# Output projection in four tiles, and the output's norm and store carried into the next chunk, in a selective-scan audio tower

**Profile.** One profiled execution on the slowest core, in us unless ns is written; L12 is line 12 of the kernel. 1 busy time (PEld: TensorE's weight loads), 2 busy tenths in 40 slices (PEclk: granted clock), 3 DMA queues, 4 the chain that ended last, 5 costly groups with the idle time before them and its releaser, 6 DMA issues.

```text
span 3229.9 us, 53223 instructions
## 1 busy us (share of the span) xinstructions
PE 2884.6 (89%) x18304; PEld 2191.4 (68%) x18304; DVE 3018.6 (93%) x2473; ACT 2990.8 (93%) x5626; POOL 2935.6 (91%) x1817
## 2 busy tenths in 40 slices
PE   7999889899899998998898889988998999899986
PEld 4676676666766766766667667666676676676765
DVE  5999999999999999999999999999999999999998
ACT  6999999999999999999999999999999999999995
POOL 4899999999999999999999999999999999999996
PEclk8999999999999999999999999999999999999998
DMA  3323232223223232232233232322322322223221
GB/s 90 95 78 98 93 97 92 87 83 99 92 88 95 79 99 92 92 92 89 87 93 97 86 92 84 98 92 91 93 80 94 94 93 91 92 79 98 88 87 58
DMA packets 102212, 290.52 MB, mean 90 GB/s; under 512 B 11376, under 2 KB 36155, under 8 KB 101947
## 3 DMA queue, kind: packets, MB, share of 16 engines
q1 hardware_dynamic: 101947, 287.12, 28.2%
HBM read 276.84 MB, written 10.24 MB: 89 GB/s over the span
## 4 chain that ended last, share of the span: by engine, by line
PE 46%; DVE 20%; issue 16%; ACT 13%; POOL 6%; DVEq 0%; DMA 0%; POOLq 0%; SPq 0%; ACTq 0%
PE y_ps L348 13%; DVE hc L986 9%; PE g_ps L348 8%; DVE g_ps L973 7%; ACT da L726 5%; PE m_ps L390 4%; PE m_ps L450 3%; POOL hc L874 3%; ACT w L670 3%; PE m_ps L427 3%; PE m_ps L397 3%; PE m_ps L404 3%; PE g_ps L488 2%; PE g_ps L489 2%; PE m_ps L348 2%
## 5 line engine op out<-in xcount | busy, mean ns | idle before, releaser
L874 POOL TENSOR_TENSOR hc<-hc,c_all 128x1000 f32<-128x1000 f32 x1022 | 2345.6, 2312 | 219.9 <-DVE hc L986 212.1
L986 DVE TENSOR_TENSOR_SCAN hc<-da,g_ps 128x1000 f32<-128x1000 f32 x1024 | 2245.7, 2227 | 107.0 <-PE g_ps L348 37.6
L726 ACT ACTIVATE da<-delta,a_neg 128x498 f32<-128x498 f32 x2048 | 1325.4, 699 | 5.7 <-DVE hc L986 4.9
L348 PEld LDWEIGHTS y_ps<-ident,hc 128*125 128x125 f32 x8192 | 1026.2, 191 | 242.8 <-issue 217.3
L348 PE MATMUL y_ps<-ident,hc 128*125 128x128 f32 x8192 | 1091.0, 277 | 6.1 <-POOL hc L874 6.1
L670 ACT ACTIVATE w<-ut,bt 125x256 f32<-125x256 f32 x2048 | 892.3, 497 | 0.5 <-issue 0.2
L348 PE MATMUL g_ps<-ident,w 125*128 125x125 f32 x4096 | 554.8, 280 | 249.5 <-DVE hc L986 219.9
L973 DVE TENSOR_TENSOR g_ps<-u,g_ps 128x1000 f32<-128x1000 f32 x512 | 609.2, 1190 | 80.9 <-PE g_ps L489 64.6
L348 PEld LDWEIGHTS g_ps<-ident,w 125*128 125x128 f32 x4096 | 458.0, 144 | 300.6 <-DVE hc L986 267.5
L381 PE MATMUL m_ps<-zt,convw 128*128 128x500 f32 x1024 | 474.4, 585 | 1.1 <-DVE a_neg L1017 1.1
L381 PEld LDWEIGHTS m_ps<-zt,convw 128*128 128x128 f32 x1024 | 189.5, 190 | 152.9 <-issue 123.1
(11 more groups left out here) (76 smaller groups left out, 2135.3 us busy)
## 6 DMA issues: line engine op xcount, KB each, us to landing
c_all<-c_rows SPq DMA_DIRECT2D x512, 500.0 KB, 3.6
xin<-x_t SPq DMA_DIRECT2D x32, 375.0 KB, 7.2
out<-out_sb SPq DMA_DIRECT2D x31, 250.0 KB
c_rows<-dbl SPq DMA_DIRECT2D x64, 31.2 KB, 1.6
c_all<-f_conv_w SPq DMA_DIRECT2D x1, 512.0 KB
c_all<-b_conv_w SPq DMA_DIRECT2D x1, 512.0 KB
out<-out_sb SPq DMA_DIRECT2D x2, 125.0 KB
hc<-f_in_w SPq DMA_DIRECT2D x1, 128.0 KB
```

What stands on the lines that cost most here:

```text
L348: return pe.matmul(dst, src, ident[0:rows, 0:rows], start=first, stop=last, is_transpose=True, skip_group_check=True)
L726: op = act.activation(states(da[n % RING])[j].rearrange("p (s t) -> p s t", s=SC)[:, :, 1:T], steps, ACT.Exp, scale=a_neg[:, p % 2, db, 2 ...
L874: pool.tensor_tensor(hc, hc, c_all[:, pair % CRING].rearrange("p n t -> p (n t)"), ALU.mult).then_inc(hc_ready, 1)
L986: dve.tensor_tensor_scan(h[n % HRING][:], da[n % RING][:], across(g_ps[n % 2]), 0.0, ALU.mult, ALU.add).then_inc(scanned, 1)
```

**Timings so far.**

| | before |
|---|---|
| median of 3 runs | 3231.66 us (3229.02 to 3232.15) |
| profiled execution, its own time | 3231.94 us |
| its span | 3229.9 us |
| VectorE busy | 3018.6 us (93%) |
| ScalarE busy | 2990.8 us (93%) |
| GpSimd busy | 2935.6 us (91%) |
| TensorE busy (matmul) | 2884.6 us (89%) |
| chain that ended last, by engine | PE 46%, DVE 20%, issue 16%, ACT 13%, POOL 6% |

**Computes.**

```python
z   = norm(h0)                                   # h0 = tokens @ W + b
# for each direction (the backward one on reversed time):
xc  = silu(conv4(z @ Win_x) + conv_b); gate = silu(z @ Win_z)
dt, B, C = split(xc @ Wx); delta = softplus(dt @ Wdt + dt_b)
h   = exp(delta * A) * h + delta * B * xc        # 256 channels x 16 states, 250 steps
y   = (sum_n h * C + xc * D) * gate
# joined:
q   = norm(0.5 * (y_f @ Wout_f + y_b @ Wout_b) + z) * g + b
h1  = h0 + q
out = h1 + norm(h1)
```

**Patch.** The statistics of the output and the power stay where they are. `norm_out` moves from step 15 of the backward phase to step 1 of the next chunk's forward phase, and the store to step 3; what is left over for the last but one chunk runs after the loop. The projection becomes four tiles of four pairs of matmul and weight load, one at each of steps 11 to 14, still in two banks; `turn` moves from step 13 to 12. ScalarE evicts the halves in steps 12 and 14, now behind the scalings of the step, and copies `zt` in step 12, behind the first half.

```diff
@@ -42,10 +42,11 @@
 CONV, GATES, XPROJ, DT, SOFTPLUS, BT, Y0, Y1, U0, U1, UT0, UT1, PARTS, GATED0, GATED1 = 0, 4, 5, 6, 7, 6, 8, 9, 8, 9, 10, 11, 7, 10, 11
 YT = (2, 3)
 
-TURN, TAIL0, TAIL1, TOKENS = (0, 13), (0, 12), (0, 14), (1, 15)
+TURN, TAIL, TOKENS = (0, 12), ((0, 11), (0, 12), (0, 13), (0, 14)), (1, 15)
+OUT0, OUT1 = (0, 12), (0, 14)
 STATS_Z, POW_Z, NORM_Z = (0, 1), (0, 3), (0, 7)
 ADD_Z, STATS_Q, POW_Q, NORM_Q = (1, 1), (1, 2), (1, 3), (1, 8)
-RESIDUAL, STATS_OUT, POW_OUT, NORM_OUT, STORE = ((1, 9), (1, 10), (1, 11)), (1, 13), (1, 14), (1, 15), (1, 15)
+RESIDUAL, STATS_OUT, POW_OUT, NORM_OUT, STORE = ((1, 9), (1, 10), (1, 11)), (1, 13), (1, 14), (0, 1), (0, 3)
 
 
 
@@ -110,9 +111,9 @@
         steps = front_jobs(m + 1) if m + 1 < PHASES else []
         steps += [(Y0, ("y", m - 1, 0)), (Y1, ("y", m - 1, 1))] if m > 0 else []
         steps += [(UT0, ("ut", m + 1, 0)), (UT1, ("ut", m + 1, 1))] if m + 1 < PHASES else []
+        steps += [(TAIL[0][1], ("tail", i - 1, 0))] if TAIL[0][0] == d and i > 0 else []
         steps += [(TURN[1], ("turn", i + 1, 0))] if TURN[0] == d and i + 1 < NCH else []
-        steps += [(TAIL0[1], ("tail", i - 1, 0))] if TAIL0[0] == d and i > 0 else []
-        steps += [(TAIL1[1], ("tail", i - 1, 1))] if TAIL1[0] == d and i > 0 else []
+        steps += [(TAIL[2][1], ("tail", i - 1, 1))] if TAIL[2][0] == d and i > 0 else []
         steps += [(TOKENS[1], ("tokens", i + 2, 0))] if TOKENS[0] == d and i + 2 < NCH else []
         jobs += [j for _, j in sorted(steps, key=lambda s: s[0])]
     return jobs + [("y", PHASES - 1, 0), ("y", PHASES - 1, 1), ("tail", NCH - 1, 0)]
@@ -319,8 +320,8 @@
             for m in range(PHASES):
                 i, d = divmod(m, 2)
                 for k in range(UNITS):
-                    if i > 0 and (d, k) == STORE:
-                        store(i - 1)
+                    if i > 1 and (d, k) == STORE:
+                        store(i - 2)
                     if k == XPROJ + 1 and m + 1 < PHASES:
                         write_c(m + 1)
                     pair = (UNITS * m + k - 3) // 2 + CRING
@@ -328,6 +329,7 @@
                         spread_c(pair)
                     if (d, k) == TOKENS and i + 3 < NCH:
                         fetch(i + 3)
+            store(NCH - 2)
             sp.wait_ge(end_out, 1)
             sp.dma_start(out_v[NCH - 1][:, 0:2], out_sb[:, 0:2]).then_inc(out_stored, 16)
             sp.wait_ge(out_ready, NCH)
@@ -439,17 +441,18 @@
                 y_skip(p, db)
                 y_turn(p, db)
 
-            def out_proj(c, part):
-
+            def out_proj(c, tile):
+
+                part, j = divmod(tile, 2)
+                if tile == 0:
+                    for n in range(4):
+                        wait_drained(pe, "y", 2 * c + n // 2, n % 2)
+                m = bank("tail", c, part)
                 for n in range(4):
-                    wait_drained(pe, "y", 2 * c + n // 2, n % 2)
-                m = bank("tail", c, part)
-                for j in range(2):
-                    at = (2 * part + j) * TP
-                    for n in range(4):
-                        mm = pe.matmul(m[0:TP, j * DM:(j + 1) * DM], yg[n // 2][:, n % 2, at:at + TP],
-                                       outw[:, n // 2, n % 2, :], start=n == 0, stop=n == 3)
-                mm.then_inc(job_filled, 1)
+                    mm = pe.matmul(m[0:TP, j * DM:(j + 1) * DM], yg[n // 2][:, n % 2, tile * TP:(tile + 1) * TP],
+                                   outw[:, n // 2, n % 2, :], start=n == 0, stop=n == 3)
+                if j == 1:
+                    mm.then_inc(job_filled, 1)
 
             def last_proj(d):
 
@@ -558,12 +561,10 @@
                             turn_u(m + 1, 0)
                         if k == UT1:
                             turn_u(m + 1, 1)
+                    if i > 0 and (d, k) in TAIL:
+                        out_proj(i - 1, TAIL.index((d, k)))
                     if i + 1 < NCH and (d, k) == TURN:
                         turn(i + 1)
-                    if i > 0 and (d, k) == TAIL0:
-                        out_proj(i - 1, 0)
-                    if i > 0 and (d, k) == TAIL1:
-                        out_proj(i - 1, 1)
                     if i + 2 < NCH and (d, k) == TOKENS:
                         tokens(i + 2)
                     if n >= LAG:
@@ -784,21 +785,22 @@
                             ut_copy(m + 1, 0)
                         if k == UT1:
                             ut_copy(m + 1, 1)
+                    for op in w_ops(W_ACT, m, k):
+                        make_w(*op)
+                    if i > 0 and (d, k) == OUT0:
+                        out_half(i - 1, 0)
                     if i + 1 < NCH and (d, k) == TURN:
                         zt_copy(i + 1)
-                    if i > 0 and (d, k) == TAIL0:
-                        out_half(i - 1, 0)
-                    if i > 0 and (d, k) == TAIL1:
+                    if i > 0 and (d, k) == OUT1:
                         out_half(i - 1, 1)
-                    for op in w_ops(W_ACT, m, k):
-                        make_w(*op)
                     if i + 2 < NCH and (d, k) == TOKENS:
                         tokens(i + 2)
                     if i > 0 and (d, k) == NORM_Q:
                         norm_q(i - 1)
-                    if i > 0 and (d, k) == NORM_OUT:
-                        norm_out(i - 1)
-
+                    if i > 1 and (d, k) == NORM_OUT:
+                        norm_out(i - 2)
+
+            norm_out(NCH - 2)
             yt_copy(PHASES - 1, 0)
             yt_copy(PHASES - 1, 1)
             act.wait_ge(out_stored, 16 * (NCH - 1))
```

**Effect.** About level: a run takes 0.45% less time than it did.

The changed kernel took 3217.09 us (median of 4 runs, 3214.37 to 3219.76) against 3231.9 us before (4 runs): ratio 0.9955, 95% interval 0.9938 to 0.9972. It is faster by about 15 us, small but clear of the noise, instead of the 64 us that were forecast, and it lies outside the range given.

A forecast was written before the change was run, and what follows sets the result against it. VectorE, 93% busy, was taken to bound the kernel, idling mid-run only where TensorE brings `g_ps` late. Gains of 37 us (step 6) and 27 us (end of forward phase) made 64 us less: 3168 us, between 3128 and 3208.

The forecast's parts named there:

- the norm's half of the sum: Step 6, forward phase: without ScalarE's wait for the shift, silu comes about 1.4 us sooner; 1.2 us a chunk, 37 us.
- the gain from the tiles: End of the forward phase: 0.87 of VectorE's 1.28 us waiting a chunk should go, 27 us over 31 chunks.
- one tile, half of 1.75, into step 11, where TensorE waits for VectorE: Step 11, forward phase: half of a 1.75 us projection half fits TensorE's wait, saving 0.87 us a chunk.
- The other side that was named: Step 12: ScalarE, blocked for the half and `turn`, loses its lead; 0.3 us more a chunk, about 3241 us; slower 0.04.

**Why the prediction was wrong.**

It had the direction and the norm's half of the sum right. What failed is the other half, the gain from the tiles: 27 us were forecast, and on top of the moved norm the tiles cost 12 us.

**The main cause.** The first projection tile, moved to step 11, takes the same `m_ps` bank as the first turned `u` of that phase. ScalarE empties that bank only behind its own work of steps 9 and 10. TensorE stood there 57 us in the whole run, 2.1 us in 25 of 31 chunks, with the next fill of `g_ps` behind it, and VectorE's waits at the end of the forward phase rose from 40 to 53 us. With ScalarE's one copy moved a step sooner and everything else as in the change, the tile no longer waited and the kernel took 3182.8 us instead of 3217.1: 34 of the 49 us by which the forecast missed. The same move without the tiles changed nothing (3207.1 against 3204.8 us). That shows the cause.

**The step that failed: "one tile, half of 1.75, into step 11, where TensorE waits for VectorE", for 27 us.** The free time of TensorE at step 11 was real. In the trace before it stood 1.66 us ahead of the fill behind that step:

```profile
1662.18 1.07 PE L348 MATMUL g_ps<-ident,w 125*128 125x125 f32 x8 [1.66 <-DVE hc L986]
```

But a free engine is not a free bank. The forecast asked whether TensorE had time for the tile, and not what had last used the bank and when that would be drained. All of it could be read beforehand: the job order names the bank, and ScalarE's timeline has the copy behind the decay of step 10. With the tiles alone the kernel took 3232.1 us, no gain at all.

**The norm's move: right.** The forecast was that ScalarE's wait for the shift delays the silu, the gate matmuls and so the fill for step 6, 1.2 us a chunk and 37 us in all. With the norm and the store moved alone the kernel was 26.6 us faster, and the wait at step 6 was gone. In a chunk in which TensorE kept its full clock the move gave 1.39 us (98.55 against 97.16 us, table below), a little more than forecast. In all it gave less, for two reasons: the forecast counted the wait in 31 chunks, where it stood in 22 (33 us in all), and stretches at half clock cost more once it was gone.

**Even with the tile's wait removed, 49 us and not 64.** The forecast let 0.41 us a chunk, 13 us, of waiting remain at the end of the forward phase; 27 us remained. One such chunk of that run, TensorE and then VectorE:

```profile
1741.07 0.62 PE L369 MATMUL m_ps<-ident,z 125*128 125x125 f32 x4 [0.47 <-ACT ut L658]
...
1743.55 2.24 DVE L988 TENSOR_TENSOR_SCAN hc<-da,g_ps 128x1000 f32<-128x1000 f32 x1 [0.71 <-PE g_ps L350]
1746.25 2.24 DVE L988 TENSOR_TENSOR_SCAN hc<-da,g_ps 128x1000 f32<-128x1000 f32 x1 [0.46 <-PE g_ps L350]
```

In 20 chunks `turn` (`m_ps<-ident,z`) waited 0.47 us for ScalarE's copy of the second turned `u`, the same fault at the other bank, and VectorE still waited 1.17 us, hardly less than the 1.28 before. In nine chunks `turn` did not wait and 0.37 us was left, about the 0.41 forecast; there VectorE had been held up at step 8 already. TensorE's pace works against the tiles as well: a fill, a tile and a sum took it 2.61 us from one fill to the next (1645.46 to 1648.07 us in that run), while VectorE needs some 2.2 us for a scan. How the 1.17 us divide between the two is not shown. In chunks at full clock the tiles were then worth 0.12 us (97.16 against 97.04 us), not 0.87.

**The other side that was named.** It was that ScalarE, blocked at step 12 for the half and the turned `z`, loses its lead. ScalarE did wait there 0.72 us, but only in the six chunks in which TensorE ran at half clock behind the stall. With its evictions put back ahead of the scalings the time was the same, 3215.8 us, although ScalarE then waited 53 us for the halves instead of 9. The loss began at step 11, and it was TensorE's.

**Why both parts together lose 12 us against the norm alone.** The lengths of the chunks, from the first scan of one to the first scan of the next, in the profiled execution of each kernel:

| us | a chunk at full clock | mean of chunks 2 to 31 |
|---|---|---|
| before | 98.55 | 98.93 |
| norm and store moved alone | 97.16 | 98.19 |
| tiles alone | 98.96 | 98.94 |
| the change | 97.64 | 98.70 |
| the change, one copy sooner | 97.04 | 97.58 |

(For the kernel before and the tiles alone the first column takes chunks with the wait at step 6.) At full clock the tiles cost 0.41 us a chunk without the norm's move and 0.48 us with it, 13 and 15 us over 31 chunks: much the same. What differs is what TensorE's stretches at half clock take, a term that the forecast did not have: 0.38 us a chunk before, nothing with the tiles alone, about 1.05 us with the norm moved, with or without the tiles, and 0.54 us with the copy sooner. So the whole change gave 0.91 us a chunk at full clock where 2.07 were forecast, and half clock took back 0.68; of the 34 us that the sooner copy gave, 0.60 us a chunk, 19 us in all, show at full clock. With the norm moved, a chunk with such a stretch in its backward phase was 1.27 us longer. With the norm in its old place the next chunk was then without the wait at step 6 (97.28 us instead of 98.55), so that the stretch cost little. The ten executions of the tiles alone fit this: their mean granted clocks went from 0.977 to 0.993 and their times only from 3228 to 3235 us, the low clocks not slower. No run changed the clock by itself, so this account is read from the traces and not shown by an experiment.

**What to carry to other kernels.**

When work is moved into a step where its engine is idle, look up which buffer it takes in the shared rotation, who drained it last, and how far back in that engine's queue the draining stands. A wait at the head of an in-order queue costs what is queued behind it, here the fill that the bottleneck needs, and not what the moved work is worth. Where such a wait shows up, moving one eviction can be worth more than the change itself: 34 us here against 15.

**What the runs showed of the hardware that was not expected.**

TensorE's clock dropped behind the short stall in some chunks. Two stretches of the changed kernel of 5.05 us each, from the start of the first tile (busy us and number of instructions of PE, PEld, DVE, ACT and POOL, then the granted clock, the share of DMA and GB/s):

```profile
1557.10:1562.15 5.05, 5.00 (x46) 5.03 (x47) 4.58 (x3) 5.05 (x12) 5.05 (x3) 1.00 0.41 145
...
1656.37:1661.42 5.05, 5.00 (x31) 5.03 (x31) 3.27 (x3) 4.81 (x10) 5.05 (x3) 0.66 0.44 161
```

Both follow a stall of 2.11 us, yet in the second TensorE was granted 0.66 of full speed on average, part of it at 1.2 instead of 2.4 GHz. It finished 31 matmuls instead of 46, and VectorE idled 3.31 us at scans 13 to 15 instead of 1.63. That was so in 6 of 31 chunks. In the profiled execution of the tiles alone, which had the same stall, it was so in none, and in that of the run without the stall in none.

More often the clock dropped with no stall at all. In the kernel with the norm and the store moved alone:

```profile
1785.84 1.54 PE L405 MATMUL m_ps<-dbl,dtw 8*128 8x500 f32 x3
```

```profile
1783.40:1788.40 5.00, 5.00 (x30) 3.04 (x28) 4.74 (x4) 5.00 (x11) 4.05 (x2) 1.00 0.35 114
1788.40:1791.40 3.00, 3.00 (x17) 3.00 (x16) 2.35 (x2) 2.95 (x5) 2.82 (x3) 0.50 0.00 0
...
1715.64:1814.08 98.44, 89.95 (x573) 68.76 (x572) 93.86 (x76) 93.62 (x177) 92.06 (x58) 0.98 0.28 92
1814.08:1911.25 97.17, 88.32 (x573) 67.13 (x572) 93.66 (x76) 92.57 (x175) 90.88 (x56) 1.00 0.28 91
```

The first line is from TensorE's timeline, the others are stretches as above. TensorE was busy for the whole first 5 us at full clock, in part with the matmuls of `dt_proj`, whose operands have 8 rows (`8x500`), and was then granted half clock. This came within 1.3 us behind `dt_proj` 23 times in the chunks 2 to 31 of that kernel, and 21 times in the changed one. The last two lines are two whole chunks, one with such a stretch and one without: 98.44 and 97.17 us. So a TensorE that is busy all the time can still lose its clock; what about that work lets it drop, no run here shows.

Over the whole run TensorE was at half clock for 105 us before (mean granted clock 0.984), 140 us after (0.978), 72 us with the tiles alone (0.989), 127 us with the norm alone (0.980) and 106 us with the stall removed (0.983).
